# The cosine product ahead of the norm's centring, and the probabilities' copy on VectorE in the gelu slot

**Profiler page.** The page is one execution under the profiler, slowest core; times in us unless marked ns, Lnnn a source line. Parts: engine busy times, 40 slices in busy tenths (PEclk is TensorE's granted clock), DMA queues, the critical chain, the costliest instruction groups (busy, mean ns, idle before and its releaser), DMA issues.

```text
span 4091.1 us, 166553 instructions
## 1 busy us (share of the span) xinstructions
PE 3726.4 (91%) x68864; PEld 2417.9 (59%) x68864; DVE 2893.2 (71%) x4178; ACT 2850.1 (70%) x4630; POOL 2588.2 (63%) x1946
## 2 busy tenths in 40 slices
PE   3888975999999999989999999999899999999997
PEld 1344423666666666666666666666566666666664
DVE  3665634777777777767777777777777777777775
ACT  3466754777777777767777677777777777777774
POOL 2221205776777777776767777767767777777773
PEclk6799987999999999999999999999999999999998
DMA  0000003655555555555555555555555555555553
GB/s 29 2 3 3 3 22 111 169 156 155 162 157 166 153 158 155 160 160 163 159 149 162 156 168 155 157 157 162 166 153 157 153 166 158 167 155 159 156 158 103
DMA packets 371294, 548.42 MB, mean 134 GB/s; under 512 B 57680, under 2 KB 268240, under 8 KB 370128
## 3 DMA queue, kind: packets, MB, share of 16 engines
q1 hardware_dynamic: 370512, 537.37, 45.9%
HBM read 21.50 MB, written 4.19 MB: 6 GB/s over the span
## 4 chain that ended last, share of the span: by engine, by line
PE 44%; DVE 14%; issue 7%; ACT 6%; DMA 5%; SPq 4%; POOL 4%; DVEq 0%; POOLq 0%; ACTq 0%
PE s_psum L1365 6%; PE ov_psum L1395 5%; DVE qk_t L1555 4%; PE qk_psum L1457 4%; PE ow_psum L1418 3%; PE qk_psum L1468 3%; SPq L982 3%; PE ov_psum L1344 3%; PE t_psum L1406 3%; DVE z L1540 3%; PE qk_psum L1309 2%; PE qk_psum L1311 2%; PE qk_psum L1310 2%; DMA swapped<-xn 2%; PE t_psum L1331 2%
## 5 line engine op out<-in xcount | busy, mean ns | idle before, releaser
L1092 POOL TENSOR_TENSOR swapped<-swapped,rope 128x512 f32<-128x512 f32 x768 | 1108.4, 1464 | 875.3 <-DMA swapped<-xn 864.6
L1555 DVE SCALAR_TENSOR_TENSOR qk_t<-norms,z 128x1024 f32<-128x1024 f32 x384 | 611.8, 1593 | 6.1 <-DMA norms<-rnx 2.8
L1190 ACT ACTIVATE v_in<-t_psum 128x512 f32<-128x512 f32 x384 | 228.3, 594 | 514.0 <-PE t_psum L1333 514.0
L1098 POOL TENSOR_TENSOR z<-z,swapped 128x512 f32<-128x512 f32 x384 | 580.6, 1512 | 0.0
L1100 POOL TENSOR_TENSOR z<-z,swapped 128x512 f32<-128x512 f32 x384 | 531.9, 1385 | 0.0
L1562 DVE TENSOR_REDUCE mx<-s_psum 128x8 f32<-128x512 f32 x384 | 265.6, 692 | 369.8 <-PE s_psum L1365 364.0
L1540 DVE TENSOR_TENSOR z<-qk_psum,rope 128x1024 f32<-128x1024 f32 x384 | 466.5, 1215 | 17.1 <-ACT xn L1155 17.1
L1155 ACT ACTIVATE xn<-qk_psum 128x1024 f32<-128x1024 f32 x384 | 392.0, 1021 | 78.2 <-PE qk_psum L1311 73.3
L1395 PEld LDWEIGHTS ov_psum<-v_sh,pT 64*32 64x32 f32 x12288 | 324.5, 106 | 203.5 <-issue 203.4
L1395 PE MATMUL ov_psum<-v_sh,pT 64*32 64x65 f32 x12288 | 382.7, 220 | 41.2 <-DMA v_sh<-v_in 18.4
L1160 ACT ACTIVATE ln_std<-xn 128x1024 f32<-128x1024 f32 x384 | 407.4, 1061 | 12.2
(11 more groups left out here) (154 smaller groups left out, 8020.1 us busy)
## 6 DMA issues: line engine op xcount, KB each, us to landing
swapped<-xn SPq DMA_DIRECT2D x768, 256.0 KB
norms<-rnx SPq DMA_DIRECT2D x1536, 128.0 KB
v_sh<-v_in SPq DMA_DIRECT2D x384, 195.0 KB
v_sh<-v_in SPq DMA_DIRECT2D x288, 65.0 KB
stage<-in_w_qkv SPq DMA_DIRECT2D x72, 128.0 KB
ln_x<-xres SPq DMA_DIRECT2D x48, 128.0 KB
ln_x<-xres SPq DMA_DIRECT2D x48, 127.8 KB
w_o<-in_w_o SPq DMA_DIRECT2D x12, 256.0 KB, 3.6
```

The costliest lines, as they stand in the source:

```text
L1092: pool.tensor_tensor(x, x, rope[:, q, 1, :], ALU.mult).then_inc(other_ready, 1)
L1098: pool.tensor_tensor(z[:, k, 0, :], z[:, k, 0, :], swapped[:, k, 0, :], ALU.add).then_inc(z_ready, 1)
L1555: dve.scalar_tensor_tensor(qk_t[:, k, :, WIN:WIN + S], rnb[:, k, :, :], RN_CLAMP, z[:, k, :, :], ALU.max, ALU.mult).then_inc(qk_ready, 1)
```

**Starting point.**

| | before |
|---|---|
| median of 3 runs | 4099.43 us |
| the profiled execution, its own time | 4093.03 us |
| its span | 4091.1 us |
| granted TensorE clock, mean | 0.964 |
| TensorE (PE) busy | 3726.4 us, 91% |
| VectorE (DVE) busy | 2893.2 us, 71% |
| ScalarE (ACT) busy | 2850.1 us, 70% |
| GpSimd (POOL) busy | 2588.2 us, 63% |

**Reference program.**

```python
x = x + attention(layernorm(x))            # first part, 16 heads of 8
y = layernorm(x)
for i in range(6):
    t = shift_tokens(y)                    # half of the channels from the token before
    q, k, v = split(t @ Wqkv[i])           # 16 heads of 64
    q, k = l2norm(q) * qs, l2norm(k) * ks
    q = q * cos * scale + rotate_half(q) * sin * scale
    k = k * cos / scale + rotate_half(k) * sin / scale
    y = local_attention(q, k, v) @ Wo[i] + y      # windows of 32, looking one window back
    xn = (s - mean(s)) / sqrt(var(s) + 1e-5) * g + bln     # s = shift_tokens(y)
    a, gate = split(xn @ W1[i] + b1[i])
    y = a * gelu(gate) @ W2[i] + b2[i] + y
return x + y
```

**Patch.** In a slot of VectorE the cosine product (`own_part`) stands ahead of `center` and `keep_variance`. In the slot of the gelu (step 8) the copy of the transposed probabilities from t_psum to pT is made by VectorE, between the cosine product and `copy_ot`, and no longer by ScalarE ahead of the table load.

```diff
@@ scalar: slot
-                    if span.live(s - 3):
+                    if span.live(s - 3) and burst is None:
                         copy_pt(l, s - 3)
                     if burst is not None:
                         act.preload_act_table_set("gelu_and_others")
@@ vector
+                def copy_pt(l, n):
+                    dve.wait_ge(pt_done, l * U + n + 1)
+                    dve.tensor_copy(flat(pT[:, :, :]), t_psum[:, :]).then_inc(pt_read, 1)
+
@@ vector: slot
                     if span.live(s - 4):
                         outputs(l, s - 4)
+                    if span.live(s):
+                        own_part(l, s)
                     b = span.batch(s, 1)
                     if b is not None:
                         center(l * B + b)
                     b = span.batch(s, 2)
                     if b is not None:
                         keep_variance(l * B + b)
-                    if span.live(s):
-                        own_part(l, s)
+                    if span.batch(s, 8) is not None and span.live(s - 3):
+                        copy_pt(l, s - 3)
                     if span.batch(s, 8) is not None and span.live(s - 4):
                         copy_ot(l, s - 4)
```

**Effect.** Run time went down by 0.87%.

| | before | after |
|---|---|---|
| median | 4103.68 us (8 runs, 4093.59 to 4122.64) | 4072.20 us (8 runs, 4056.52 to 4081.56) |
| ratio, with its 95% interval | | 0.9913 (0.9889 to 0.9938) |
| profiled execution, its own time | 4093.03 us | 4075.50 us |
| its span | 4091.1 us | 4073.4 us |
| granted TensorE clock, mean | 0.964 | 0.961 |

A forecast was written before the change was run, and what follows sets the result against it. The prediction took TensorE as busiest engine (91% of the span), stopping at hand-overs from VectorE. Per batch 0.3 - 0.5 - 0.4 = -0.6 us, times 48 is -29 us, so 4071 us, range 4048 to 4092.

The forecast's parts named there:

- The centring slot: Up-projection no longer waits for the centring ahead of the cosine product; about 0.5 us of TensorE wait removed per batch.
- The variance slot: One slot after the centring, same order, again an up-projection behind the cosine product; taken as 0.4 us gained per batch.
- The late copy: Gelu slot: VectorE's copy of the probabilities ends after the output transpose's old start; TensorE loses about 0.85 us.
- only 0.3 us stays: Gelu slot's net cost: products with V now wait for TensorE, not the root; VectorE's centring slot absorbs part; about 0.3 us.
- Sum: Three slots per batch: 0.3 - 0.5 - 0.4 = -0.6 us; times 48 is -29 us, so 4071 us.
- The rival: Whole 0.85 us stays on TensorE, only centring's 0.5 us returns: +17 us, 4116 us; slower by over 0.2%: chance 0.08.

**Why the prediction was right.**

The prediction said 4071 us, in 4048 to 4092; the kernel took 4072.2 us, ratio 0.9913 (0.9889 to 0.9938). The main cause of the gain is the order on VectorE: with the cosine product ahead of the centring and the variance copy and nothing else changed, the kernel took 4053.27 us against 4103.35, ratio 0.9876. The copy on VectorE works against it: alone it made the kernel slower, 4120.74 us, ratio 1.0031. The waits that the prediction named were the right ones; two of its three sizes were estimates that no row gave, and that they came out close is in part luck. The slot lengths below are means over some 40 batches of one profiled execution each. Point by point:

- *The centring slot gives 0.5 us per batch, as the up-projection no longer waits for the centring.* The mechanism held. The size was 0.59 us from transpose to up-projection (1.15 us before, 0.56 after) and 0.65 us by the slot's length (10.12 to 9.47). The term was a little small because it counted only the wait behind the transpose's modelled end; in an unbroken row the next matmul starts about 0.1 to 0.2 us ahead of that end (2036.65 against 2036.09 + 0.66). In the four traces with the new order there the slot is 0.57 to 0.65 us shorter than before.
- *The variance slot gives 0.4 us.* Measured 0.41 us by the slot (9.37 to 8.96), 0.40 us from transpose to up-projection (0.90 to 0.50). The prediction took this size without a row. Its own way of counting in the centring slot, the idle time behind the transpose's modelled end, gives 0.24 us here, so the close match is luck. With the order changed in the centring slot alone the kernel took 4073.19 us, and the variance slot kept 9.31 us: two gains, not one passed on.
- *The late copy costs TensorE 0.85 us at the output transpose.* It waited 0.88 us in one gelu slot looked at, 45.1 us in all 46 in which the copy moved (the prediction counted 48).
- *Of this only 0.3 us stays, since the next products with V used to wait for the root and now wait for TensorE, and VectorE's centring slot absorbs a part.* The gelu slot grew by 0.35 us (9.33 to 9.68). In one gelu slot of each trace, counted from the output product, the root was ready after 7.59 us before and after 7.00 us now. Before, TensorE began the products with V 0.11 us behind the root; now it began them straight behind its out-projection, 1.27 us after the root was ready. VectorE's normalising product, which before ran until the outputs' turn, is done early and VectorE waits 1.00 us for those products; TensorE's own next wait for VectorE's output product fell from 0.89 to 0.53 us. VectorE's wait for ScalarE at the root fell by more, from 1.81 to 0.28 us, because VectorE also came to it later. These places are read from the traces; no run takes one of them away by itself. The prediction named them but did not work the 0.3 us out of them. The rival, that the whole 0.85 us stays and the time is 4116 us, would have needed a gelu slot of about 10.2 us.
- *Sum, -0.6 us per batch.* The three slots gave +0.35 - 0.65 - 0.41 = -0.71 us, and all eight -0.50 us, as the other five were 0.21 us longer in that execution. Times 48 that is 34 and 24 us; the medians, 4103.68 and 4072.20 us, lie 31 us apart, where the prediction took off 29 us from the 4099.43 us it started with. Whether the 0.21 us are scatter or a further cost of the late copy is not shown. The times leave little for such a cost: the late copy added 17 us to the kernel before and 19 us to the kernel with the new order, 0.38 and 0.41 us in each of 46 gelu slots, of which the gelu slot itself shows 0.37 and 0.32.

The prediction took the copy's lateness as given. What it did not weigh is that the lateness comes from the copy's place alone: with the copy ahead of the cosine product on the same engine the whole change took 4040.88 us, ratio 0.9844, its transpose did not wait, and the gelu slot fell to 9.01 us.

On moving work between these engines the Trainium skill, Perfetto Trace Analysis, section Optimizing Scalar/DVE Operations, says that offloading from VectorE to ScalarE may make sense where VectorE is saturated. This case's trace has the two at 71% and 70% before, so neither is, and the change moves work the other way; what decided here was who waits for the operation moved.

**What to carry to other kernels.**

On an engine that runs its list in order, put what releases the busiest engine first and what only feeds a later slot into the wait that follows: here two operations of 0.68 us, each ahead of the cosine product in one slot of eight, cost some 50 us of 4103. When work moves to another engine, look at what it stands behind there: the same 0.68 us copy on the same engine made TensorE wait 0.88 us behind the 1.21 us product and not at all ahead of it, 4072.20 against 4040.88 us with the new order. Work out a delay to the next point where something else was late already: of 0.88 us of delay at the transpose, 0.35 us reached the length of the slot.

**What the runs showed of the hardware.**

One switch of ScalarE's function tables took 1.28 us here, and the instruction behind it started 0.02 us after its end. ScalarE's timeline of after:

```profile
2024.74 1.07 ACT L1160 ACTIVATE ln_std<-xn 128x1024 f32<-128x1024 f32 x1
2025.82 1.28 ACT L1252 ACT_TABLE_LOAD   x1
2027.12 1.49 ACT L1233 ACTIVATE xn<-xn 128x1536 f32<-128x1536 f32 x1
2028.62 1.28 ACT L1254 ACT_TABLE_LOAD   x1
2029.92 0.38 ACT L1165 ACTIVATE norms<-ov_psum 128x256 f32<-128x256 f32 x1
```

From the end of the squares (2025.81) to the gelu (2027.12) is 1.31 us, which is also the median over the 114 loads of this trace. The Trainium skill, ScalarE: Activation LUTs, section What ACT_TABLE_LOAD costs, states about 1283 ns for the load, which this trace agrees with, and a further drain of about 1380 ns, some 2.66 us for a switch. This trace shows no such gap on either side of either load, so for this kernel 1.31 us a switch is the measured price.
